# The first half's attention prologue, one tile later in the first feed-forward

**Profile.** The page is one execution under the profiler, slowest core; times in us unless marked ns, Lnnn a source line. Parts: engine busy times, 40 slices in busy tenths (PEclk is TensorE's granted clock), DMA queues, the critical chain, the costliest instruction groups (busy, mean ns, idle before and its releaser), DMA issues.

```text
span 148.6 us, 2871 instructions; the slowest of 8 cores (146.4 to 148.6 us)
## 1 busy us (share of the span) xinstructions
PE 138.9 (93%) x1044; PEld 118.7 (80%) x1044; DVE 98.6 (66%) x252; ACT 70.2 (47%) x140; POOL 48.2 (32%) x74
## 2 busy tenths in 40 slices
PE   6599999999999999699869999999799999999992
PEld 6578877677789999699747598689799988888991
DVE  0666797565776866953793754997599665656652
ACT  3126657876764654345645064263434634434400
POOL 4362533336196393316650010000211032033030
PEclk9999999999999999999999999999999999999999
DMA  4598993241011123000000000002000063010002
GB/s 81 132 257 237 220 264 103 86 130 38 0 40 28 39 46 62 24 20 0 0 4 0 4 0 2 4 2 71 0 4 0 21 125 121 24 35 17 18 0 71
DMA packets 10131, 8.65 MB, mean 58 GB/s; under 512 B 1462, under 2 KB 8318, under 8 KB 10118
## 3 DMA queue, kind: packets, MB, share of 16 engines
q1 hardware_dynamic: 9890, 8.19, 21.2%
q10 hardware_dynamic: 228, 0.29, 0.5%
HBM read 8.16 MB, written 0.29 MB: 57 GB/s over the span
## 4 chain that ended last, share of the span: by engine, by line
PE 74%; issue 11%; DVE 7%; DMA 3%; ACT 1%; POOL 1%; SPq 0%; DVEq 0%; POOLq 0%
PE y L762 6%; PE y L763 6%; PE y L761 6%; PE z L782 6%; PE z L787 6%; PE z L783 6%; PE N L761 3%; PE N L762 3%; PE N L763 3%; PE Q L897 3%; DMA b1c<-in_b 3%; PE DEN L787 3%; PE DEN L782 3%; PE DEN L783 3%; PE y L1077 2%
## 5 line engine op out<-in xcount | busy, mean ns | idle before, releaser
L1128 DVE SCALAR_TENSOR_TENSOR hl<-z,hh 128x512 fp32r<-128x512 f32 x46 | 31.6, 688 | 18.8 <-ACT hh L581 18.4
L581 ACT ACTIVATE hh<-z 128x512 fp32r<-128x512 f32 x46 | 27.5, 598 | 34.1 <-PE z L787 33.7
L511 POOL TENSOR_TENSOR acc<-acc,gy 128x256 f32<-128x256 f32 (+1 forms) x18 | 16.7, 929 | 42.6 <-DVE gy L1152 42.6
L761 PE MATMUL y<-hh,w2h 128*128 128x256 f32 (+1 forms) x72 | 24.4, 339 | 0.0
L782 PE MATMUL z<-xTh,w1h 128*128 128x256 f32 (+1 forms) x76 | 22.2, 311 | 0.0
L762 PE MATMUL y<-hl,w2h 128*128 128x256 f32 (+1 forms) x72 | 21.9, 305 | 0.0
L763 PE MATMUL y<-hh,w2l 128*128 128x256 f32 (+1 forms) x72 | 21.9, 304 | 0.0
L783 PE MATMUL z<-xTh,w1l 128*128 128x256 f32 (+1 forms) x76 | 21.6, 302 | 0.0
L787 PE MATMUL z<-xTl,w1h 128*128 128x256 f32 (+1 forms) x76 | 18.1, 303 | 0.0
L1128 DVE SCALAR_TENSOR_TENSOR hl<-DEN,hh 128x512 fp32r<-128x512 f32 x18 | 12.4, 690 | 8.2 <-ACT hh L581 7.9
L581 ACT ACTIVATE hh<-DEN 128x512 fp32r<-128x512 f32 x18 | 10.8, 599 | 11.5 <-PE DEN L787 11.3
(11 more groups left out here) (219 smaller groups left out, 284.3 us busy)
## 6 DMA issues: line engine op xcount, KB each, us to landing
stage<-in_w SPq DMA_DIRECT2D x15, 256.0 KB, 7.1
gate<-gates_dr SPq DMA_DIRECT2D x14, 128.0 KB, 2.8
gate<-gates_dr SPq DMA_DIRECT2D x6, 256.0 KB, 3.8
x<-in_x SPq DMA_DIRECT2D x2, 128.0 KB, 3.9
stage<-in_w ACTq DMA_DIRECT2D x1, 256.0 KB, 4.1
out<-x SPq DMA_DIRECT2D x2, 128.0 KB, 1.7
phq<-in_wkv SPq DMA_DIRECT2D x1, 128.0 KB, 5.1
phq<-in_wq SPq DMA_DIRECT2D x1, 64.0 KB, 3.6
```

Of the source, the lines that this page charges most:

```text
L511: pool.tensor_tensor(acc[:, tokens(q)], acc[:, tokens(q)], gy[:, q % 2, 0:width(q)], ALU.add).then_inc(acc_done, 1)
L581: act.activation(hh[:, v % RING, :], z_of(v), ACT.Relu).then_inc(h_hi, 1)
L761: pe.matmul(out, a_hi, b_hi, start=start, stop=False)
L1128: dve.scalar_tensor_tensor(hl[:, v % RING, :], z_of(v), 0.0, hh[:, v % RING, :].bitcast(F32), ALU.max, ALU.subtract).then_inc(h_lo, 1)
```

**Starting point.**

| what | value |
|---|---|
| median of 3 runs | 150.45 us (150.04 to 150.96) |
| the profiled execution | 150.34 us, span 148.6 us on core 3 (cores 146.4 to 148.6) |
| TensorE matmul / VectorE / ScalarE / GpSimd busy | 138.9 / 98.6 / 70.2 / 48.2 us |
| granted TensorE clock | full on core 3 in all slices |
| rounding of one tile, ScalarE (L581) | 598 to 599 ns |
| split of one tile, VectorE (L1128) | 688 to 690 ns |
| chain that ended last | TensorE 74%, issue 11%, VectorE 7% |

**Reference program.**

```python
def ffn(x):                       # runs before and after the attention, on layernorm(x)
    logits = x @ gate_w.T + gate_b; probs = softmax(logits)
    gate = probs kept for the two best of 8 experts, 0 elsewhere
    h = relu(einsum('nd,edh->neh', x, w1) + b1)      # 8 experts, 128 -> 512
    y = einsum('neh,eho->neo', h, w2) + b2           # 512 -> 128
    return einsum('ne,neo->no', gate, y)
def attention(x):                 # on layernorm(x)
    n = rms_norm(x, gamma)
    q, k, v = heads(n @ w_q) / 4, heads(n @ w_kv)    # 8 heads of 16
    q, k = taylor2(q), taylor2(k)                    # 1, x, x x^T / sqrt(2)
    out = (q @ (k^T v)) / max(q @ sum(k), 1e-5)
    return out @ w_out
x = x + 0.5 * ffn(layernorm(x)); x = x + attention(layernorm(x)); x = x + 0.5 * ffn(layernorm(x))
```

**Patch.** Five pieces of work of the first half move by one tile number: the transposes of the normalised half from u = 30 to 31, ScalarE's rounding of them from 30 to 31, VectorE's low part from 31 to 32, keys and values with their copies from 32 and 33 to 33 and 34, and the first key features on VectorE from 34 to 35. On TensorE each stands behind the first layer of its tile and ahead of the second layer of the tile three before. The operations are the same.

```diff
--- before.py
+++ after.py
@@ -710,11 +710,11 @@
                             scale_weights(SCALE_UNITS.index(u))
                         if u in ROUND_UNITS:
                             round_weights(ROUND_UNITS.index(u))
-                        if u == 30:
+                        if u == 31:
                             round_xT(LN_ATTN)
-                        if u in (32, 33):
-                            copy_kv(0, u - 32)
-                            place_kv(u - 32)
+                        if u in (33, 34):
+                            copy_kv(0, u - 33)
+                            place_kv(u - 33)
                     else:
                         if u == 0:
                             exps(1)
@@ -1046,9 +1046,9 @@
                         centre_weights()
                     if u == 28:
                         transpose_sum(0)
-                    if u == 30:
+                    if u == 31:
                         transpose_xn(LN_ATTN)
-                    if u == 32:
+                    if u == 33:
                         keys_values(0)
                 else:
                     if u == 0:
@@ -1326,7 +1326,7 @@
                         second_expert(0)
                     if u == 5:
                         gate_values(0)
-                    if u == 31:
+                    if u == 32:
                         split_xT(LN_ATTN)
                 else:
                     if u == 1:
@@ -1368,7 +1368,7 @@
                         statistics(LN_ATTN)
                     if u == 29:
                         normed(LN_ATTN)
-                    if u == 34:
+                    if u == 35:
                         key_features(0, 0)
                 else:
                     if u in (1, 2):
```

**Estimate beforehand.** The prediction took TensorE to bound the kernel, its matmuls gapless around the change except for one 1.15 us wait. Sum: 150.45 - 1.15 (wait filled) + 0.1 (slips) = 149.4 us, range 148.9 to 150.2 us.

**Outcome.** The edit saved 0.53% of the run time.

The changed kernel takes 149.67 us (median of 20 runs) against 150.21 us for the kernel before (20 runs). The ratio is 0.9947, with a 95% interval of 0.9927 to 0.9966: faster by 0.80 us (0.51 to 1.10 us, one minus the ratio, times 150.21 us). The ratio compares the fast runs alone and is not the quotient of the two medians, which lie 0.54 us apart. The profiled execution took 148.48 us.

The account below looks back on a forecast made before the run.

Parts of the forecast that it names:

- The wait ahead of the normalised transposes goes, since two ready layers fill it.: TensorE after tile 30's first layer: second layer of tile 27 and first of tile 31 fill the whole 1.15 us wait.
- the 0.27 us given: At the normalised transposes: TensorE was to reach them at 63.23 us, 0.27 us after the normalised half (xa) is ready.
- Keys and values just fit behind the low part; 0.1 us for slips.: Keys and values start at 64.88 us, third matmul 65.3 us; low part ready near 65.1 to 65.2 us; 0.1 us off.
- The end of the second copy of keys and values: Copy to end near 67.6 us, ahead of the sum transposes, which move about 1.1 us earlier to 68.3 us.
- Everything behind follows TensorE, and the gain should reach the end.: After the sum transposes: all later work moves earlier with TensorE, so the gain reaches the end, at 149.4 us.
- The strongest way to a slower end: Low part or copies come one tile late; TensorE keeps the 1.15 us wait and loses 0.68 us more: 151.1 us.

**Why the prediction was right in the outcome, and which step failed.**

The kernel became faster by 0.80 us (0.51 to 1.10 us; the medians are 0.54 us apart); 1.05 us was forecast, and 149.67 us lies near the forecast 149.4 us. The main cause is that TensorE no longer waits for the first half as VectorE normalises it (xa), worth 1.31 us from start to start, and that about 0.8 us of the lead is given back one stage later, where a VectorE product is held up by GpSimd.

- *The wait ahead of the normalised transposes goes, since two ready layers fill it.* Right. The transposes now start 0.23 us behind the matmul ahead of them instead of 1.54 us. The term was put at 1.15 us, the recorded idle; from start to start it was 1.31 us. The margin was thinner than the 0.27 us given: TensorE came 0.09 us behind the normalised half (61.88 against 61.79 us).
- *Keys and values just fit behind the low part; 0.1 us for slips.* Right in kind: the low part of the normalised half (nTl, which VectorE splits off) was there at 63.73 us, 0.22 us ahead of their third matmul, which needs it, and the transposes of the second half's sum of expert outputs (the sum transposes) came 1.39 us earlier, where about 1.1 us was forecast. The end of the second copy of keys and values, put near 67.6 us, does not follow from the forecast's own numbers: keys and values were to move from 65.35 to 64.88 us, which brings the copy's end from 67.80 to 67.33 us; on the clock of the kernel before it was 67.17 us.
- *"Everything behind follows TensorE, and the gain should reach the end."* This step failed. Behind those transposes VectorE adds the sum to the second half, and TensorE waits for the add. That wait of 0.52 us was there before the change and had been left out, as only one gap of TensorE was named; it grew to 1.29 us. The move of the first key features from tile 34 to 35 was not followed on VectorE: their product (128x128) came to stand between the last gating (the last expert's output times its gate) and that add. And the second layer of tile 29, now ahead of keys and values, lets GpSimd end its last sum sooner and start its two key products 2.70 us earlier, so that they lie on VectorE's product. It took 1.90 us instead of 0.28 us, and the add waited behind it. With that product moved behind the add, the kernel took 148.37 us (ratio to the kernel before 0.9879, 0.9844 to 0.9913). With GpSimd's second product held back and VectorE's order untouched, the product took 0.28 us and the kernel 149.19 us (0.9928, 0.9898 to 0.9957). With the features alone moved in the kernel before, it took 152.56 us (1.0164, 1.0127 to 1.0201).

That the sum came out near is in part luck: the lead at the sum transposes was 0.3 us larger than forecast, which made up for some of the 0.8 us that the forecast did not see.

VectorE's product has both inputs in SBUF, and so has GpSimd's; the product ended at 68.80 us, right behind GpSimd's at 68.64 us. The Trainium skill, "SBUF — State Buffer", section "Who interferes with whom", says that a VectorE instruction with two SBUF inputs contends with a GpSimd instruction that reads SBUF. The same section of the Trainium skill says that the port pair the two engines share is an exclusive lock, and that the order of issue decides who blocks. The traces agree: 1.90, 1.93 and 1.91 us beside GpSimd's long products (128x896), 0.90 us beside the shorter ones (128x336), 0.28 us without any. They also agree with the remark of the Trainium skill in that section that a VectorE instruction with at most one SBUF input, outside the two-port modes, does not contend with GpSimd: the last gating, which reads its sum from PSUM, took 0.48 us in the midst of the products. That GpSimd's product caused the hold is shown by holding that product back; that the ports are the means is the account of the Trainium skill, and no run here separates it from another.

The sizes fit on the trace: TensorE was 1.39 us ahead at the sum transposes, 0.61 us at the transposes behind the add and 0.68 us at VectorE's copy of the key sums (16.91 to 16.23 us behind its split of tile 29), against 0.80 us in the time. The strongest way to a slower end, copies or the low part a tile late, did not come about: the second copy ended 0.86 us before the sum transposes (65.45 + 0.53 against 66.84 us).

**What to carry to other kernels.**

When one engine's wait is filled, follow every engine whose work comes free with it: here GpSimd started 2.70 us earlier and met a VectorE instruction that it had missed before. Look for a short VectorE instruction whose two inputs lie in SBUF, next to long GpSimd products, and above all ahead of something TensorE waits for; put it behind that. A change that moves several pieces together can hold one that costs by itself (the key features' move, 152.56 us alone against 150.35 us) beside one that pays (the rest, 148.89 us without it).

**What the runs showed of the hardware.**

- A VectorE instruction that is held up by GpSimd shows as busy, not as idle: the key feature product (L1279) grew from 0.28 to 1.90 us, and no wait is listed for VectorE. The mean of that line's four instructions, 0.84 us, does not tell which of them was held. Even a step of 2 elements per partition is held: L1169, in the statistics, took 0.71 us beside a key product of GpSimd before and 0.17 us for the other half. It reads a single tensor, so two inputs are not the whole condition.
- The wait that the change filled may itself hold some of this. Of the two instructions that write the normalised half (L1183) in the kernel before, the first took 0.611 us beside a sum on GpSimd (61.90 to 62.62 us) and the second 0.333 us. The 0.28 us between them would come off that wait; no run moved the sum.
- In the kernel with the key features' move alone, TensorE waited 2.5 us on cores 0 and 3 alike, but its granted clock fell behind the wait on core 3 and not on core 0. Stretches on core 3 and then core 0 (us: busy time of PE, PEld, DVE, ACT, POOL with counts, granted clock, DMA share, GB/s):

```profile
68.00:74.00 6.00, 3.52 (x27) 3.33 (x27) 5.68 (x14) 1.56 (x3) 4.23 (x4) 0.92 0.00 0
74.00:80.00 6.00, 4.90 (x62) 3.62 (x64) 3.48 (x8) 2.90 (x10) 2.19 (x3) 0.79 0.01 3
```

```profile
68.00:74.00 6.00, 3.52 (x32) 3.33 (x31) 5.01 (x11) 1.65 (x6) 4.27 (x3) 1.00 0.00 0
74.00:80.00 6.00, 4.55 (x75) 3.46 (x77) 4.61 (x13) 3.46 (x10) 2.80 (x3) 1.00 0.01 3
```

  A mean of 0.79 lies between the clock's two levels, 2.4 GHz (1.00) and 1.2 GHz (0.50). From VectorE's split of tile 29 to its copy of the key sums core 3 took 19.95 us and core 0 18.75 us, so the stretch at the lower clock goes with 1.20 us more. The mean clock of cores 2, 3 and 4 over the span was 0.988 to 0.989, that of the others 0.999 or 1.000. What sets the cores apart was not tried. It plays no part in the changed kernel's profile, where the mean clock of the slowest core is 1.000.
